# Graph attention heads: one mask AND for two tiles, an ELU of fewer operations, one more tile compared by VectorE in odd heads

**Profile.** How to read it: one execution, slowest core, us unless ns; L and a number is a source line. 1 busy time by engine, 2 the same in 40 slices (tenths; PEclk the granted TensorE clock), 3 DMA queues, 4 the chain that set the end, 5 groups by cost and what they waited for, 6 DMA issues and landing times.

```text
span 1094.6 us, 17458 instructions
## 1 busy us (share of the span) xinstructions
PE 1036.7 (95%) x7349; PEld 603.8 (55%) x7349; DVE 643.0 (59%) x1137; ACT 472.4 (43%) x645; POOL 31.1 (3%) x52
## 2 busy tenths in 40 slices
PE   3879999999599999999999999999999999999988
PEld 2527989999344854764444444444444444444435
DVE  5597999999951461461378127721684147613785
ACT  5558699999550261371233013401341123302334
POOL 4020200000000000000000000000000000000000
PEclk9999999999899999999999999999999999999999
DMA  8910112111240140044012000110011001200002
GB/s 151 118 61 2 41 40 78 41 40 60 68 106 1 31 78 1 1 77 154 1 20 39 20 1 15 25 39 1 1 40 39 1 1 20 49 10 1 1 1 78
DMA packets 80777, 42.38 MB, mean 39 GB/s; under 512 B 63925, under 2 KB 77626, under 8 KB 79674
## 3 DMA queue, kind: packets, MB, share of 16 engines
q1 hardware_dynamic: 77626, 37.06, 13.5%
q0 software_dynamic: 2304, 4.20, 3.9%
q10 hardware_dynamic: 768, 0.00, 0.0%
HBM read 34.88 MB, written 4.26 MB: 36 GB/s over the span
## 4 chain that ended last, share of the span: by engine, by line
PE 75%; DVE 10%; issue 2%; ACT 1%; DVEq 0%
PE ps L492 36%; PE ps L725 14%; PE ps L721 14%; PE ps L538 5%; DVE arena L1201 3%; PE ps L636 3%; DVE arena L1188 2%; PE ps L622 1%; DVE arena L1131 1%; PE ps L669 1%; PE ps L542 1%; DVE arena L1172 0%; ACT arena L1042 0%; PE ps L676 0%; DVE arena L1137 0%
## 5 line engine op out<-in xcount | busy, mean ns | idle before, releaser
L492 PE MATMUL ps<-arena 128*128 128x512 fp8e4 x1792 | 391.1, 381 | 10.9 <-DVE arena L438 10.9
L492 PEld LDWEIGHTS ps<-arena 128*128 128x128 f16 x1792 | 175.9, 98 | 224.1 <-ACT arena L459 11.4
L529 DVE SCALAR_TENSOR_TENSOR arena<-ps,arena 128x512 f16<-128x512 f32 x56 | 38.5, 691 | 264.4 <-ACT arena L523 264.3
L881 ACT ACTIVATE arena<-arena 128x2048 fp8e4<-128x2048 f32 x96 | 183.6, 1987 | 3.1 <-PE ps L636 3.1
L721 PE MATMUL ps<-arena 128*128 128x512 f16 x720 | 175.0, 379 | 0.0
L725 PE MATMUL ps<-arena 128*128 128x512 f16 x720 | 175.0, 379 | 0.0
L523 ACT ACTIVATE arena<-ps 128x512 f16<-128x512 f32 x56 | 33.2, 596 | 269.9 <-PE ps L492 269.9
L636 PE MATMUL ps<-arena 128*128 128x132 f16 x2048 | 128.4, 224 | 8.0 <-DVE arena L1131 6.3
L636 PEld LDWEIGHTS ps<-arena 128*128 128x128 fp8e4 x2048 | 122.2, 99 | 10.5 <-DVE arena L1131 5.8
L1370 DVE SCALAR_TENSOR_TENSOR ps<-degb,vcol,ps 128x512 f32<-128x512 f16 x120 | 88.9, 752 | 60.5 <-PE ps L725 60.3
L725 PEld LDWEIGHTS ps<-arena 128*128 128x128 f16 x720 | 70.5, 98 | 84.9
(11 more groups left out here) (138 smaller groups left out, 753.4 us busy)
## 6 DMA issues: line engine op xcount, KB each, us to landing
arena<-source_scores SPq DMA_DIRECT2D x8, 1024.0 KB, 4.8
arena<-in_adj_t POOLq DMA_DIRECT2D x16, 256.0 KB, 20.7
arena<-in_x SPq DMA_DIRECT2D x2, 1024.0 KB, 7.5
residual<-arena SPq DMA_DIRECT2D x1, 2048.0 KB, 7.7
arena<-residual SPq DMA_DIRECT2D x1, 2048.0 KB, 8.4
out<-arena SPq DMA_DIRECT2D x8, 256.0 KB, 2.1
arena<-arena SPq DMA_TRANSPOSE x112, 2.5
arena<-in_l_r_t SPq DMA_DIRECT2D x3, 256.0 KB, 2.8
```

The costliest lines, as they stand in the source:

```text
L492: mm = nc.tensor.matmul(PS[:, n, :], HN[:, t, s, k * P:(k + 1) * P], adj[:, t, c * CH:(c + 1) * CH], start=(t == 0 and s == 0), stop=(t == ...
L529: nc.vector.scalar_tensor_tensor(QT[:, 1, k, c * CH:(c + 1) * CH], PS[:, n, :], 1.0 / ST, QT[:, 0, k, c * CH:(c + 1) * CH], ALU.mult, ALU. ...
L881: a_.activation(MS[:, n % NM, :], SBC[h % 2], ACT.Relu, scale=BIG, bias=BIGS[:, h, t:t + 1], saturate=False).then_inc(y_act, 1)
```

**Timings so far.**

- median of 3 runs: 1094.69 us (1094.39 to 1094.91)
- the profiled execution's own time, its span: 1096.35 us, 1094.6 us
- PE busy over the span: 1036.7 us (95%)
- DVE busy: 643.0 us (59%)
- ACT busy: 472.4 us (43%)
- sums of one head taken out of PSUM (L1131) begin at: 144.33, 169.85, 193.21, 216.64, 262.66, 282.09 us (heads 1, 2, 3, 4, 6, 7)
- first matmul of layer two: 299.04 us

**Computes.**

```python
h = relu(layernorm(x))
# layer one: 8 heads of 32 columns
h = (h @ W_w.T + W_b).reshape(Bn, H, D)
e = leaky_relu(s_src[:, None, :] + s_dst[None, :, :], negative_slope=0.2)
e = where(adj[:, :, None] == 0, -1e9, e)
attn = softmax(e, axis=1)
x = x + elu(einsum('ijh,jhd->ihd', attn, h).reshape(Bn, H * D))
# layer two
h = relu(layernorm(x))
agg = mask @ h / maximum(deg, 1.0)
combined = concatenate([h @ W_self + b_self, agg @ W_nb + b_nb], axis=-1)
x = x + relu(combined @ W_comb + b_comb)
# layers three and four follow; each begins with a layernorm of x
```

**Patch.**

- One AND on VectorE covers two neighbouring tiles (1024 int32 per partition); TensorE waits once for each pair, at the even tile. The sums of the head before, at tiles 2 and 3, now follow each other with no AND between them.
- The ELU was min(x, 0), exp, max(x, 0) + exp, then (... - 1) + residual: four operations for a head, three of them on VectorE. Now max(x, 0) is added to the residual straight away, ScalarE takes exp of x itself, and min(exp, 1) is added to the residual: two operations on VectorE. The -1 is no longer subtracted in layer one; a layernorm does not see a constant, and layer two subtracts it in its bias row and in its last sum.
- In odd heads VectorE compares tiles 2, 5, 8, 11 and 14 (five), ScalarE the other eleven. Even heads keep four and twelve.
- Comparisons by VectorE are issued one pair ahead of their AND; the exp of the head before goes behind the 11th of ScalarE's tiles (10th before), and the residual is added at tile 14, behind the AND of tiles 14 and 15 (at tile 13 before).

```diff
-        ON_DVE = (2, 6, 10, 14)
-        ON_ACT = [t for t in range(T) if t not in ON_DVE]
+        ON_DVE = [(2, 6, 10, 14) if h % 2 == 0 else (2, 5, 8, 11, 14) for h in range(H)]
+        ON_ACT = [[t for t in range(T) if t not in ON_DVE[h]] for h in range(H)]
...
-                    pe.wait_ge(m_ready, h * T + t + 1)
+                    if t % 2 == 0:
+                        pe.wait_ge(m_ready, (h * T + t) // 2 + 1)
...
-                act.wait_ge(neg_ready, n)
-                a_.activation(TN[:, lo:hi], TN[:, lo:hi], ACT.Exp).then_inc(exp_ready, 1)
+                act.wait_ge(divided, n)
+                a_.activation(TN[:, lo:hi], TSUM[:, lo:hi, 0, 0:DH], ACT.Exp).then_inc(exp_ready, 1)
...
-                    if k == 9 and h >= 1:
+                    if k == 10 and h >= 1:
                         elu_exp(h, 0, T)
...
-            def negative(h, lo, hi, n):
+            def positive(h, lo, hi, n):
                 sync(divided, n)
-                v.tensor_scalar(TN[:, lo:hi], TSUM[:, lo:hi, 0, 0:DH], 0.0, None, ALU.min).then_inc(neg_ready, 1)
-
-            def elu(h, lo, hi, n):
+                xs = X[:, lo:hi, h * DH:(h + 1) * DH]
+                v.scalar_tensor_tensor(xs, TSUM[:, lo:hi, 0, 0:DH], 0.0, xs, ALU.max, ALU.add).then_inc(pos_done, 1)
+
+            def residual(h, lo, hi, n):
                 sync(exp_ready, n)
-                v.scalar_tensor_tensor(TSUM[:, lo:hi, 0, 0:DH], TSUM[:, lo:hi, 0, 0:DH], 0.0, TN[:, lo:hi],
-                                       ALU.max, ALU.add).then_inc(elu_done, 1)
-
-            def residual(h, lo, hi, n):
-                sync(elu_done, n)
+                sync(pos_done, n)
                 xs = X[:, lo:hi, h * DH:(h + 1) * DH]
-                v.scalar_tensor_tensor(xs, TSUM[:, lo:hi, 0, 0:DH], -1.0, xs, ALU.add, ALU.add).then_inc(x_heads, 1)
-
-            ENDS = {4: ratio, 5: total, 6: share_of, 7: divide, 8: negative, 12: elu, 13: residual}
+                v.scalar_tensor_tensor(xs, TN[:, lo:hi], 1.0, xs, ALU.min, ALU.add).then_inc(x_heads, 1)
+
+            ENDS = {4: ratio, 5: total, 6: share_of, 7: divide, 8: positive, 14: residual}
...
-                    if t + 1 in ON_DVE:
-                        compare(h, ON_DVE.index(t + 1))
-                    if t in ON_DVE:
-                        sync(y_dve, NV * h + ON_DVE.index(t) + 1)
-                    else:
-                        sync(y_act, NA * h + ON_ACT.index(t) + 1)
-                    v.tensor_tensor(MS_BITS[:, n % NM, :], MS_BITS[:, n % NM, :], AT_BITS[:, t, :], ALU.bitwise_and)\
-                        .then_inc(m_ready, 1)
+                    if t % 2 == 0:
+
+                        for t_next in (t + 2, t + 3):
+                            if t_next in ON_DVE[h]:
+                                compare(h, ON_DVE[h].index(t_next))
+                        for t_now in (t, t + 1):
+                            if t_now in ON_DVE[h]:
+                                sync(y_dve, V_AT[h] + ON_DVE[h].index(t_now) + 1)
+                            else:
+                                sync(y_act, A_AT[h] + ON_ACT[h].index(t_now) + 1)
+                        v.tensor_tensor(MS_BITS[:, n % NM:n % NM + 2, :], MS_BITS[:, n % NM:n % NM + 2, :],
+                                        AT_BITS[:, t:t + 2, :], ALU.bitwise_and).then_inc(m_ready, 1)
...
             divide(*first)
-            negative(*first)
+            positive(*first)
             ratio(*rest)
             total(*rest)
             share_of(*rest)
-            elu(*first)
             divide(*rest)
-            negative(*rest)
+            positive(*rest)
             residual(*first)
             for i in range(2):
                 norm_vector(1, HN, HT, i, own_row(1))
-            elu(*rest)
             residual(*rest)
...
-                            v.tensor_tensor(b_row[0:1, 0:D], b_row[0:1, 0:D], PS[0:1, 1, 0:D], ALU.add)\
+                            v.scalar_tensor_tensor(b_row[0:1, 0:D], b_row[0:1, 0:D], -1.0, PS[0:1, 1, 0:D], ALU.add, ALU.add)\
...
-                        v.scalar_tensor_tensor(X[:, t, :], SV2[:, t % 2, :], 0.0, X[:, t, :], ALU.max, ALU.add)\
+                        v.scalar_tensor_tensor(X[:, t, :], SV2[:, t % 2, :], -1.0, X[:, t, :], ALU.max, ALU.add)\
```

More of the change, by code:

```diff
@@ L211, in gnn_stack_kernel @@
         base_mm, base_cp, t_sum = sem("base_mm"), sem("base_cp"), sem("t_sum")
-        mixed, share_out, divided, neg_ready, exp_ready, elu_done, x_heads = (sem(n) for n in (
-            "mixed", "share_out", "divided", "neg_ready", "exp_ready", "elu_done", "x_heads"))
+        mixed, share_out, divided, pos_done, exp_ready, x_heads = (sem(n) for n in (
+            "mixed", "share_out", "divided", "pos_done", "exp_ready", "x_heads"))
         w1_in, wc_mm, wc_hi, wc_lo = sem("w1_in"), sem("wc_mm"), sem("wc_hi"), sem("wc_lo")
@@ L242, in mat @@
             return a.rearrange("(k p) d -> p k d", p=P)
-        ON_DVE = (2, 6, 10, 14)
-        ON_ACT = [t for t in range(T) if t not in ON_DVE]
-        NA, NV = len(ON_ACT), len(ON_DVE)
+        ON_DVE = [(2, 6, 10, 14) if h % 2 == 0 else (2, 5, 8, 11, 14) for h in range(H)]
+        ON_ACT = [[t for t in range(T) if t not in ON_DVE[h]] for h in range(H)]
+        V_AT = [sum(len(ON_DVE[g]) for g in range(h)) for h in range(H + 1)]
+        A_AT = [h * T - V_AT[h] for h in range(H + 1)]
         PER = 3
@@ L291, in _ @@
             for h in range(2, H):
-                sp.wait_ge(y_act, NA * (h - 1))
-                sp.wait_ge(y_dve, NV * (h - 1))
+                sp.wait_ge(y_act, A_AT[h - 1])
+                sp.wait_ge(y_dve, V_AT[h - 1])
                 scores_of(h)
@@ L874, in _ @@
                 act.wait_ge(sbc_in[h % 2], 16 * (h // 2 + 1))
-                for k, t in enumerate(ON_ACT):
+                for k, t in enumerate(ON_ACT[h]):
                     n = h * T + t
@@ L1164, in divide @@
                     .then_inc(divided, 1)
-            def negative(h, lo, hi, n):
+            def positive(h, lo, hi, n):
                 sync(divided, n)
-                v.tensor_scalar(TN[:, lo:hi], TSUM[:, lo:hi, 0, 0:DH], 0.0, None, ALU.min).then_inc(neg_ready, 1)
-            def elu(h, lo, hi, n):
+                xs = X[:, lo:hi, h * DH:(h + 1) * DH]
+                v.scalar_tensor_tensor(xs, TSUM[:, lo:hi, 0, 0:DH], 0.0, xs, ALU.max, ALU.add).then_inc(pos_done, 1)
+            def residual(h, lo, hi, n):
                 sync(exp_ready, n)
-                v.scalar_tensor_tensor(TSUM[:, lo:hi, 0, 0:DH], TSUM[:, lo:hi, 0, 0:DH], 0.0, TN[:, lo:hi],
-                                       ALU.max, ALU.add).then_inc(elu_done, 1)
-            def residual(h, lo, hi, n):
-                sync(elu_done, n)
+                sync(pos_done, n)
                 xs = X[:, lo:hi, h * DH:(h + 1) * DH]
-                v.scalar_tensor_tensor(xs, TSUM[:, lo:hi, 0, 0:DH], -1.0, xs, ALU.add, ALU.add).then_inc(x_heads, 1)
-            ENDS = {4: ratio, 5: total, 6: share_of, 7: divide, 8: negative, 12: elu, 13: residual}
+                v.scalar_tensor_tensor(xs, TN[:, lo:hi], 1.0, xs, ALU.min, ALU.add).then_inc(x_heads, 1)
+            ENDS = {4: ratio, 5: total, 6: share_of, 7: divide, 8: positive, 14: residual}
             def compare(h, k):
-                t = ON_DVE[k]
+                t = ON_DVE[h][k]
                 n = h * T + t
```

**Predicted.** Three engines nearly level, VectorE binding heads 0, 1 and the last; gains of 0.2, 0.8, 0.5, 0.8 and 0.7 us less 0.4 lost make 2.6 us, so 1092.1 us, 8 times in 10 between 1089.4 and 1095.2.

**After the run.** The edit hardly moved the run time (+0.20%).

| | before | after |
|---|---|---|
| median | 1094.39 us (1092.40 to 1095.48, 19 runs) | 1095.99 us (1094.53 to 1098.59, 19 runs) |
| ratio to before, 95% interval | | 1.0020 (1.0014 to 1.0027) |
| profiled execution's own time, its span | 1096.35 us, 1094.6 us | 1095.36 us, 1093.5 us |
| TensorE, VectorE, ScalarE busy | 1036.7, 643.0, 472.4 us | 1034.7, 640.5, 465.6 us |

The change makes the kernel slower: by 1.6 us between the medians, and by 0.14 to 0.27% by the interval of the ratio, which leaves out 1. Yet VectorE and ScalarE have less to do (2.5 and 6.8 us), and the profiled span is even 1.1 us shorter. That last number misleads: the profiled execution of the kernel before took 1096.35 us, above all its 19 timed runs.

What follows compares the result with a forecast made beforehand.

Steps and rivals of the forecast that it cites:

- heads 0 and 1: First two heads, taken as bound by VectorE: 0.2 us gained.
- head 2: An even head, where VectorE's net work falls by 0.85 us: 0.8 us gained.
- heads 3 and 4: An odd and an even head, VectorE busy 24.00 of 24.00 us before: 0.5 us gained together.
- heads 5 and 6: Later heads with ScalarE full: its relief and sums with no AND between them remove TensorE waits, 0.8 us for both.
- last head: Set by VectorE: one more comparison, last AND frees 32 matmuls instead of 16, residual moves behind it: 0.4 us lost.
- VectorE's net is -0.85 us in even heads and +0.4 in odd ones: VectorE per head: merged ANDs save 0.5 us, the lost ELU operation about 0.35; odd heads add a 1.28 us comparison.
- The end of the stage: Behind the last head, two ELU operations of 0.41 us or less leave the chain: 0.7 us gained.
- The merged ANDs: On VectorE, eight merged ANDs save 0.5 us a head, from an estimated fixed part of about 0.06 us per operation.
- The strongest way to the other side: VectorE limits odd heads: 0.8 us lost in each of four, 1 in the last, 1096.9 us; slower by over 0.2%: 0.11.

Runs made afterwards that it cites:

- second profile of the kernel before: The kernel before, run and profiled once more with nothing changed: 1094.03 us, ratio 0.9998 (0.9989 to 1.0007).

**Why the prediction was wrong.**

The main cause of the measured outcome is the fifth comparison on VectorE in the odd heads. Without it the changed kernel took 1090.73 us, 3.6 us less than the kernel before (ratio 0.9969); with it 1095.99, 1.6 us more. Put alone into the kernel before, it cost 3.7 us (1094.15 to 1097.82). The rest of the change is good, and the comparison takes away more than it brings. The forecast was 2.6 us less, 1092.1. Of the 5.3 us that the comparison costs in the changed kernel, 3.6 are three delays of 1.2, seen head by head in the traces; the rest goes with low clocks and is not settled.

By stretches, gained and lost against the second profile of the kernel before:

| | forecast | measured |
|---|---|---|
| heads 0 and 1 | 0.2 gained | 0.15 gained |
| head 2 | 0.8 gained | 0.55 lost |
| heads 3 and 4 | 0.5 gained | 1.4 lost |
| heads 5 and 6 | 0.8 gained | 0.9 lost |
| last head | 0.4 lost | 0.34 gained |
| from there to layer two | 0.7 gained | 0.6 gained |

**"VectorE's net is -0.85 us in even heads and +0.4 in odd ones", so heads 1 to 4 gain.** This step failed. The engine times were about right (without the comparison VectorE's busy time in head 6 fell by 0.73 us, 22.44 to 21.71; with it in head 5 it rose by 0.43, 22.43 to 22.86). Adding an even and an odd head into one balance was not. The 12 mask buffers let VectorE and ScalarE run ahead of TensorE, but at every head VectorE has to take the finished sums out of PSUM in its place in the queue, and later to wait for unmasked groups (1.09 us idle in head 6). What it saves in an even head beyond TensorE's pace of 22.87 us becomes idle time; what an odd head adds is paid in full unless that head has idle time that the comparison can use. That these read-outs are what keeps savings from being carried over is argued from the traces; no run changed them or the number of buffers. The price is shown: with the second comparison moved behind the sums, heads 1, 3 and 7 took 1.2 us more each than with four tiles, the length of a comparison, and head 5, where VectorE had 1.2 us to spare, 0.04. Heads 3 and 4 together are 1.4 us longer than before (1.3 us of it by a low clock, below), where four tiles made them 1.1 shorter.

**"In heads 5 and 6 the relieved ScalarE, and PSUM sums with no AND between them, take away waits": 0.8 us gained.** Measured 0.9 lost. The full ScalarE (23.00 of 23.00 us) was no limit that a tile less could lift: with twelve tiles on it in every head, heads 5 and 6 took 22.88 and 22.87 us; with eleven in head 5 that head took 22.87. Twelve comparisons and the exp take ScalarE 22.8 and 0.5 us, more than a head lasts, but it had run ahead by then and its lead lasted to the end. Only the joining of the sums was right, and it gave 0.13 us to each head (with single ANDs head 5 took 23.01, as before), as TensorE's weight loads alone take 22.43. The relief became idle time: in the stretch of the last head ScalarE is busy 9.2 of 19.1 us instead of 14.2 with four tiles. And in head 6 a new wait arose that the prediction had not seen. The comparison of tile 5 stands ahead of the sums of the head before, delays them by 1.2 us, and holds TensorE's next head: 24.07 us against 22.87. Heads 2 and 4 show the same 1.2 us, so three even heads pay for a comparison of the odd head behind them.

**A granted clock of 0.93 in head 3** adds 1.3 us in the profiled execution of the changed kernel. TensorE had waited 2.35 us in a row for late sums, and then the clock was 0.70 between 168 and 172 us and 0.88 to 176, means of its two levels. TensorE at the start of head 3 in the changed kernel, then with four tiles:

```profile
169.13 0.78 PE L639 MATMUL ps<-arena 128*128 128x132 f16 x9 [2.35 <-DVE arena L1134]
170.13 4.68 PE L639 MATMUL ps<-arena 128*128 128x132 f16 x55 [0.22 <-DVE arena L1134]
```

```profile
167.82 0.68 PE L639 MATMUL ps<-arena 128*128 128x132 f16 x9 [1.16 <-DVE arena L1134]
168.83 3.34 PE L639 MATMUL ps<-arena 128*128 128x132 f16 x55 [0.33 <-DVE arena L1134]
```

With four tiles it waited 1.16 us there and the clock stayed at 1.00. Three delays of 1.2 and this 1.3 make 4.9 us, close to the 5.3 between the medians. That the longer wait brought the low clock is not shown: the kernel before had one in head 2 (0.68 at 148 us) after waits of 1.40 and 0.93 us, and in its second profile, after the same waits, none. How often other executions have it isn't known. The kernel with the second comparison behind the sums, nearly as slow, had none in its heads but one near the kernel's end, worth 1.7 us. So about 1.7 of the 5.3 us isn't settled.

**The end of the stage.** Forecast 0.7 us for two fewer ELU operations in the chain; measured 0.6. Right. The last head was forecast to lose 0.4; it gained 0.34, and with four tiles it gained as much (0.33). The comparison of tile 5 had already been paid for in head 6: put behind the sums it made the last head 20.30 us long. The 0.33 come from the residual moved behind the last AND, the merged ANDs and the shorter ELU together; no run parts them, but with single ANDs the last head took 19.13, so the ANDs have little share.

**The merged ANDs.** The estimate was 0.5 us of VectorE a head; undoing them alone cost 1.0 us in all by the medians and 0.3 by the profiled executions up to layer two, since VectorE's time counts only in some heads. Two single ANDs hold the queue for 1.20 us from the first's start to the next operation's, a merged one for 1.14. The Trainium skill, "VectorE: DVE Perf Modes", section on the trn2 errata, says that a large tile pays the gap between instructions once and many small ones pay it each; the 0.06 us of this case agree in direction.

**The strongest way to the other side** was named as "the fifth comparison and the coarser hand-over of pairs", at 0.8 us in each of four odd heads and 1 more in the last, with 1096.9 us; any outcome slower by over 0.2% was given a chance of 0.11. The measured 1095.99 us lies at that line (0.15% by the medians, 0.20% by the ratio). The first half was the truth, though with 1.2 us at three places and nothing more in the last head; the second half was wrong, as single ANDs were slower still. VectorE, busy 27.40 of 27.40 us in heads 1 and 2 and 24.00 of 24.00 in heads 3 and 4 of the kernel before, should have given more weight to a change that adds 1.28 us to exactly that engine.

**What to carry to other kernels.**

Balance engines head by head, not on average: here twelve buffers did not carry VectorE's savings from one head to the next, in which it had a result to read back at a fixed place of its queue. Work shifted to another engine costs its full length (1.2 us) where that engine is at the round's limit, and even where it has idle time if that time lies ahead of the work in its queue; where it fits into idle time it costs almost nothing (0.05 us). Time the parts of a bundle one by one: here the merged ANDs, the shorter ELU and the new order together gave 3.6 us and the comparison took away 5.3. What the ELU and the order gave by themselves no run shows.

**What was not expected of the hardware.**

Low granted clocks come and go between executions of one and the same kernel: two profiles of the kernel before differ by 2.6 us in their span (1094.6 and 1092.0 us), and the later one has no clock under 0.97 in any 4 us stretch between 60 and 288 us, where the first has 0.58 at 68 us and 0.68 at 148. TensorE had waited 2.17 us ahead of the first of these stretches, and 1.40 and 0.93 us ahead of the other, and just as long at the same places in the later profile. In the low stretch pairs of 512-column matmuls took 1.06 us, and 0.59 in the later profile. What such a stretch costs depends on the engine that sets the pace: 1.3 us in head 3 of the changed kernel, nothing beyond the comparison's 1.2 us in head 3 of the kernel before with five tiles, where VectorE was busy all the time. A single profile can therefore rank two kernels the wrong way round, as it did here (1093.5 us after, 1094.6 before).
